# Gathers paced by their own landings, and alternate tiles of seven half-width steps on the two sides of the array, in a recommendation tower

### Which function is being tuned?

```python
e  = stack([tbl_f[ids[:, f]] for f in range(32)], axis=1)      # 512 x 32 x 16
xk = x0 = e
for W in (W0, W1, W2):                                         # hk = 32, 64, 64 -> 64
    xk = relu(einsum('bmd,bhd,mhk->bkd', x0, xk, W))
    outs.append(sum(xk, axis=2))
h = concatenate(outs + [dense_ctx], axis=1)                    # 512 x 208
y = relu(relu(h @ W_top1 + b_top1) @ W_top2 + b_top2) @ W_top3
```

### What was edited?

There are two parts. Gathers 9 to 47 lose every wait on TensorE's progress and on spreads; instead gathers 11, 14, 17, ... 47 each wait until the gather in front has landed. Gathers from 48 on keep their waits.

Seven narrow steps (`PAIRED`) contract each tile whole, 512 columns in one matmul, alternately into partitions 0 to 63 and 64 to 127 of the bank, so that each side holds the sum of every other tile. ScalarE copies the bank to SBUF (`fold`), two matmuls with a stacked pair of identities add the sides and put the column halves where they were (`join`), and the ReLU follows. The join stands one item behind the step's last contraction in TensorE's list.

```diff
-PACED = {12: 1, 13: 2, 14: 4, 17: 5, ..., 46: 33, 47: 34, 48: 36, ...}
+PACED = {48: 36, 49: 37, 51: 38, ...}
-BEHIND_SPREAD = {10: 1, 11: 3, 15: 4, 24: 5, 26: 6, 36: 7, 43: 8, 45: 9, 55: 10, 61: 11, 80: 12, 85: 13, 93: 14}
-AFTER_ROW = (8,)
+BEHIND_SPREAD = {10: 1, 55: 10, 61: 11, 80: 12, 85: 13, 93: 14}
+AFTER_ROW = (8, 11, 14, 17, 20, 23, 26, 29, 32, 35, 38, 41, 44, 47)
+PAIRED = [(2, 0), (1, 1), (1, 2), (2, 1), (2, 2), (1, 3), (2, 3)]
...
+    for step in PAIRED:
+        at = max(i for i, item in enumerate(program) if item[0] == step and item[1] in ("v", "p")) + 2
+        program.insert(at, (step, "join", 0))
...
+            def fold(step):
+                j = JOINED.index(step)
+                contracted(step)
+                if j:
+                    act.wait_ge(joined, j)
+                nc.scalar.activation(folds[:, :], acc[:, ORDER.index(step) % 2, :], ACT.Copy).then_inc(folded, 1)
...
                 for j, (kt, z) in enumerate(pieces):
+                    if step in PAIRED:
+                        side = tiles_of(step).index(kt)
+                        last = nc.tensor.matmul(acc[side % 2 * HID:(side % 2 + 1) * HID, ORDER.index(step) % 2, 0:cols],
+                                                w_sb[layer][:, kt, :], z,
+                                                start=side < 2, stop=side >= HHALF * TILES - 2)
+                        continue
...
+            def join(step):
+                half = BLOCKS[step[1]][2] // 2
+                pe.wait_ge(folded, JOINED.index(step) + 1)
+                for ab in range(2):
+                    last = nc.tensor.matmul(acc_of(step, ab), pairs_sb[:, :], folds[:, ab * half:(ab + 1) * half],
+                                            start=True, stop=True)
+                last.then_inc(joined, 1)
```

More of the change, by code:

```diff
@@ L87 @@
     (0, 1, 0, 2), (1, 7): (3, 4, 0), (0, 8): (8,)}
-PACED = {12: 1, 13: 2, 14: 4, 17: 5, 18: 6, 19: 7, 20: 8, 22: 9, 24: 11, 25: 14, 26: 15, 28: 16, 29: 17, 30: 18,
[5 rows of a table removed]
-BEHIND_SPREAD = {10: 1, 11: 3, 15: 4, 24: 5, 26: 6, 36: 7, 43: 8, 45: 9, 55: 10, 61: 11, 80: 12, 85: 13, 93: 14}
-AFTER_ROW = (8,)
+PACED = {48: 36, 49: 37, 51: 38, 53: 40, 54: 41, 56: 43, 57: 44, 59: 45, 60: 46, 61: 47, 62: 48, 63: 49, 64: 51, 67:
[3 rows of a table added]
+BEHIND_SPREAD = {10: 1, 55: 10, 61: 11, 80: 12, 85: 13, 93: 14}
+AFTER_ROW = (8, 11, 14, 17, 20, 23, 26, 29, 32, 35, 38, 41, 44, 47)
+PAIRED = [(2, 0), (1, 1), (1, 2), (2, 1), (2, 2), (1, 3), (2, 3)]
 TURN_LEAD, TURN_STEP = 4, 1
@@ L298 @@
 TENSOR = tensor_program()
-ORDER = sorted(BEGUN, key=lambda step: max(i for i, (of, who, u) in enumerate(TENSOR) if of == step))
+ORDER = sorted(BEGUN, key=lambda step: max(i for i, (of, who, u) in enumerate(TENSOR) if of == step and who != "join"))
 POOLS = [(step, u) for step in BEGUN for u in range(len(pool_units(step)))]
@@ L318 @@
 SPREADS = [(step, g) for step, who, g in TENSOR if who == "spread"]
+JOINED = [step for step, who, g in TENSOR if who == "join"]
 WAVES = [(step, g) for step, who, g in TENSOR if who == "wave"]
@@ L358 @@
 SUMS_AFTER, SUMS_LAST = sum_places()
-RELU_LAG, SPREAD_LAG, RELAY_LAG, OWN_LEAD = PAIR, PAIR, 9 * PAIR, 2 * PAIR
+RELU_LAG, JOIN_LAG, SPREAD_LAG, RELAY_LAG, OWN_LEAD = PAIR, PAIR, PAIR, 9 * PAIR, 2 * PAIR
 def scalar_program():
@@ L367, in scalar_program @@
     for step in BEGUN:
-        due.append((COLUMNS[vectors_to(step)] + RELU_LAG, "relu", step, 0))
+        if step in PAIRED:
+            due.append((COLUMNS[vectors_to(step)] + RELU_LAG, "fold", step, 0))
+        due.append((COLUMNS[vectors_to(step)] + (JOIN_LAG if step in PAIRED else 0) + RELU_LAG, "relu", step, 0))
         for g in range(HHALF if step[0] else 0 if burst(step) else 1):
@@ L381, in scalar_program @@
                 due.append((max(free, first - OWN_LEAD), "put", step, g))
-    puts, late = sorted((item for item in due if item[1] != "relu"), key=lambda item: FACTORS.index(item[2:])), 0
+    relus = [item for item in due if item[1] in ("fold", "relu")]
+    puts, late = sorted((item for item in due if item not in relus), key=lambda item: FACTORS.index(item[2:])), 0
     for k, (at, *work) in enumerate(puts):
@@ L386, in scalar_program @@
         puts[k] = (late, *work)
-    due = [item for item in due if item[1] == "relu"] + puts
+    due = relus + puts
     return [work for _, *work in sorted(due, key=lambda item: item[0])]
@@ L394, with cin_dlrm @@
 assert [step for what, step, g in SCALAR if what == "copy"] == COPIED
-def cin_dlrm(nc, table, ids, first_row, unit, turned, across, w0a, w0b, w0c, w1, w2, wt1, bt1, wt2,
+def cin_dlrm(nc, table, ids, first_row, unit, pairs, turned, across, w0a, w0b, w0c, w1, w2, wt1, bt1, wt2,
              bt2, wt3, wt1_dense, dense, out):
@@ L427, in cin_dlrm @@
         unit_sb = sb("unit_sb", [P, P])
+        pairs_sb = sb("pairs_sb", [P, HID])
+        folds = sb("folds", [P, N])
         turned_sb = sb("turned_sb", [P, L0TILES, P])
@@ L470, in cin_dlrm @@
         pz_ready, pz_used = sem("pz_ready"), sem("pz_used")
+        folded, joined = sem("folded"), sem("joined")
         relu_done, sums_done = sem("relu_done"), sem("sums_done")
@@ L559, in _ @@
             sp.dma_start(across_sb[:, :], across).then_inc(unit_in, 16)
+            sp.dma_start(pairs_sb[:, :], pairs).then_inc(unit_in, 16)
             sp.dma_start(w0a_sb, w0a).then_inc(w0_in, 16)
@@ L891, in copy_hidden, with contracted @@
                                      ACT.Copy).then_inc(hidden_copied, 1)
-            def relu(step):
-                n = ORDER.index(step)
+            def contracted(step):
                 act.wait_ge(vz_used, vectors_to(step))
@@ L897, in relu @@
                     act.wait_ge(pz_used, pools_used_to(step))
+            def fold(step):
[4 more added lines that the diff above has]
+                nc.scalar.activation(folds[:, :], acc[:, ORDER.index(step) % 2, :], ACT.Copy).then_inc(folded, 1)
+            def relu(step):
+                n = ORDER.index(step)
+                if step in PAIRED:
+                    act.wait_ge(joined, JOINED.index(step) + 1)
+                else:
+                    contracted(step)
                 if n >= RRING:
@@ L928, in _ @@
                     copy_hidden(step, g)
+                elif what == "fold":
+                    fold(step)
                 else:
@@ L1028, in contract, with tiles_of @@
                 last.then_inc(vz_used if who == "v" else pz_used, 1)
+            def tiles_of(step):
+                out = []
+                for of, who, u in TENSOR:
+                    if of == step and who == "v":
+                        g, t, nt = vector_units(step)[u]
+                        out += [g * TILES + t + j for j in range(nt)]
+                    elif of == step and who == "p":
+                        g, t = pool_units(step)[u]
+                        out.append(g * TILES + t)
+                return out
+            def join(step):
[5 more added lines that the diff above has]
+                last.then_inc(joined, 1)
             def top1_first(m):
@@ L1045, in top1_half @@
                                         start=False, stop=(m + ab) % 2 == 1)
-            pe.wait_ge(unit_in, 48)
+            pe.wait_ge(unit_in, 64)
             for _ in range(WARMING):
@@ L1062, in _ @@
                     spread(step)
+                elif who == "join":
+                    join(step)
                 else:
@@ L1176 @@
         "table": table, "ids": ids, "first_row": first_row, "unit": unit.reshape(P, P),
+        "pairs": np.tile(np.eye(HID, dtype=np.float32), (2, 1)),
         "turned": turned.reshape(P, L0TILES, P), "across": across.reshape(P, P),
```

### What did one profiled run look like?

The page is one execution under the profiler, slowest core; times in us unless marked ns, Lnnn a source line. Parts: engine busy times, 40 slices in busy tenths (PEclk is TensorE's granted clock), DMA queues, the critical chain, the costliest instruction groups (busy, mean ns, idle before and its releaser), DMA issues.

```text
span 333.7 us, 4669 instructions
## 1 busy us (share of the span) xinstructions
PE 304.5 (91%) x1798; PEld 124.3 (37%) x1798; DVE 281.5 (84%) x172; ACT 49.3 (15%) x70; POOL 246.0 (74%) x195
## 2 busy tenths in 40 slices
PE   0298899989997989899999999999999999999997
PEld 0254455544443443233333333333333333333334
DVE  0039698899999999999999999999998979999110
ACT  1010002020111210110222201120231012020011
POOL 5666778777777897899979978979979487659200
PEclk9997999999999999999999999999999999999999
DMA  6274865657769989696999797924899985230000
GB/s 184 73 197 118 227 193 156 201 133 247 241 193 292 331 298 298 186 327 205 318 294 340 250 314 220 300 26 165 297 385 329 306 243 126 49 95 0 2 0 0
DMA packets 34160, 68.09 MB, mean 204 GB/s; under 512 B 5722, under 2 KB 14938, under 8 KB 34138
## 3 DMA queue, kind: packets, MB, share of 16 engines
q1 hardware_dynamic: 23418, 56.77, 51.2%
q10 hardware_dynamic: 6624, 9.96, 10.2%
q0 software_dynamic: 4096, 1.06, 3.6%
HBM read 55.51 MB, written 2.03 MB: 172 GB/s over the span
## 4 chain that ended last, share of the span: by engine, by line
PE 70%; DVE 12%; DMA 7%; issue 6%; POOL 4%; SPq 1%; DVEq 0%; ACT 0%
PE acc L1025 59%; DVE vz L791 12%; DMA fields_sb<-fields 4%; POOL gathered L705 4%; PE factor L955 2%; PE acc L1021 2%; PE factor L1037 2%; DMA gathered<-in_table,index 1%; PE factor L992 1%; PE factor L1032 1%; DMA fields<-gathered 1%; PE factor L1044 1%; DMA first_sb<-in_first_row 1%; PE acc L1037 1%; PE factor L969 0%
## 5 line engine op out<-in xcount | busy, mean ns | idle before, releaser
L791 DVE TENSOR_TENSOR vz<-fields_sb,factor 128x1024 f32<-128x1024 f32 (+3 forms) x113 | 230.2, 2089 | 9.4 <-PE factor L955 5.8
L1025 PE MATMUL acc<-vz,w_sb 128*64 128x512 f32 (+1 forms) x1232 | 227.3, 506 | 11.1 <-DVE vz L791 9.1
L705 POOL DMA_INDIRECT gathered<-in_table,index x128 | 121.6, 950 | 43.2 <-issue 28.1
L1025 PEld LDWEIGHTS acc<-vz,w_sb 128*64 128x64 f32 x1232 | 85.9, 139 | 136.3 <-issue 91.4
L732 POOL TENSOR_TENSOR pz<-fields_sb,hidden 128x1024 f32<-128x1024 f32 (+1 forms) x52 | 118.0, 2295 | 18.5 <-DMA hidden<-relu_out 9.6
L1025 PE MATMUL acc<-pz,w_sb 128*64 128x512 f32 (+1 forms) x208 | 50.6, 579 | 0.0
L907 ACT ACTIVATE relu_out<-acc 128x512 f32<-128x512 f32 (+1 forms) x30 | 15.3, 512 | 151.9 <-PE acc L1025 120.0
L876 ACT ACTIVATE factor<-hidden 128x1024 f32<-128x1024 f32 (+1 forms) x23 | 20.2, 880 | 64.9 <-DMA hidden<-relu_out 29.5
L791 DVE TENSOR_TENSOR vz<-rotated,factor 128x2048 f32<-128x2048 f32 x12 | 26.9, 2278 | 0.1
L1025 PEld LDWEIGHTS acc<-pz,w_sb 128*64 128x64 f32 x208 | 14.4, 137 | 29.5 <-issue 24.7
L841 DVE TENSOR_REDUCE feats<-relu_out 128x32 f32<-128x512 f32 (+1 forms) x30 | 17.1, 570 | 7.0 <-ACT relu_out L907 6.9
(11 more groups left out here) (37 smaller groups left out, 63.5 us busy)
## 6 DMA issues: line engine op xcount, KB each, us to landing
fields_sb<-fields SPq DMA_DIRECT2D x48, 512.0 KB, 5.5
rotated<-fields SPq DMA_DIRECT2D x24, 512.0 KB, 6.2
fields_sb<-fields SPq DMA_DIRECT2D x32, 256.0 KB, 3.9
hidden<-relu_out ACTq DMA_DIRECT2D x30, 256.0 KB, 5.8
own<-fields SPq DMA_DIRECT2D x6, 512.0 KB
gathered<-in_table,index POOLq DMA_INDIRECT x128, 4.3
hidden<-relu_out ACTq DMA_DIRECT2D x16, 128.0 KB, 4.5
fields<-gathered SPq DMA_DIRECT2D x6, 256.0 KB, 3.6
```

The costliest lines, as they stand in the source:

```text
L705: nc.gpsimd.indirect_dma_start(gathered[:, pair % GRING, j, :], None, table, bass.IndirectOffsetOnAxis(ap=index[:, i:i + 1], axis=0)).then ...
L791: nc.vector.tensor_tensor(vz[:, at:at + nt, 0:cols].rearrange("p t (a n) -> p t a n", n=half), src[:, t:t + nt, col:col + cols].rearrange( ...
L1025: last = nc.tensor.matmul(acc_of(step, ab), w_sb[layer][:, kt, :], z[:, ab * half:(ab + 1) * half], start=start and j == 0, stop=stop and ...
```

### What were the times without the change?

| what | value |
|---|---|
| time, median of 3 runs | 335.68 us (335.31 to 337.73) |
| profiled execution's own time, and its span | 335.47 us, 333.7 us |
| PE (TensorE matmul) busy | 304.5 us (91%), 1,798 instructions |
| DVE (VectorE) busy | 281.5 us (84%) |
| POOL (GpSimd) busy | 246.0 us (74%) |
| ACT (ScalarE) busy | 49.3 us (15%) |
| chain that ended last | PE 70%, DVE 12%, DMA 7%, issue 6%, POOL 4% |
| gathers, issue to landing, median of 128 | 4.3 us |
| POOL issuing gathers (L705) | 121.6 us busy, 43.2 us idle before them |
| contraction of vz (L1025) | 227.3 us busy, 1,232 instructions |

### What did the forecast say?

Two engines, VectorE and TensorE, were taken to share the limit, with the gathers deciding: pairing zero, overlapping stalls +7 us at quiet landings, up to 12 more at median landings, taken as +9. Predicted 344.5 us, range 336 to 356.

### Did it help?

Run time went up by 6.6%.

The changed kernel takes 357.58 us (median of 10 runs, 355.36 to 359.81) against 335.65 us for the kernel before (10 runs); the ratio is 1.0659, with a 95% interval of 1.0622 to 1.0695. The forecast was 344.5 us with a range of 336 to 356: the direction was right, the size less than half of what was measured.

A forecast was written before the change was run, and what follows sets the result against it.

The forecast's parts named there:

- the prediction's sum: Up to gather 31: sixteen gaps of 1.25 us, seven of 2.63, about 1 us of small products; 7 us late, taken as +9.
- Time lost early is not won back: From about 70 us VectorE makes products without a pause, PE busy 9.30 of 10 us, so earlier losses stay.
- A landing wait costs at least 1.4 us: Gathers 11 to 29: a gather waiting for a landing starts 2.63 us after its forerunner, a free one 1.25 us.
- The prediction's larger price: Gather landing waits: a median landing of 4.3 instead of 2.5 us would add up to 1.8 us each, 12 us more.
- Gather 31 decides: Block 3's last gather starts at 54.5 instead of 47.27 us, 7 us late, delaying block 2's tile loads and so VectorE.
- Block 2's narrow product slips and stalls TensorE: The product behind gather 33 slips from 50.89 to about 59.6 us; TensorE wants it at 54.66; overlaps the other stall.
- The pairing counts as zero, give or take 2 us: At seven step ends, an extra ScalarE copy and two joining matmuls, about 1.5 us latency each, mostly behind other work.
- Half of the weight loads go, and gain nothing: In TensorE's narrow steps half the weight loads go, but they overlap matmuls; a pair of tiles takes as long as before.
- The strongest way to the other side: Freed gathers run ahead, landings near 2.4 us, block 2's loads not limiting, early VectorE idle shrinks: 333 us; over 1% faster 0.12.

### Why the prediction had the direction right and less than half of the size

The main cause of the loss is the time that GpSimd spends waiting for landings between gathers 11 and 47. It delays the rows of the wide blocks and everything behind them in GpSimd's list, and all kernels but the one with freely running gathers need 266 to 269 us from the last gather of the first wide block (gather 47) on. That gather starts at 89.99 instead of 69.45 us, 20.5 us later, and the profiled execution is 22.1 us longer. With the thirteen new landing waits taken away and the rest of the change left in, the kernel took 339.57 us instead of 357.58: they cost 18.0 us. The paired contraction alone took 339.42 us against 335.84 for the kernel before: 3.6 us. Together that is 21.6 of the measured 21.9 us. Set against the prediction's sum: it priced the waits up to gather 31 at 9 us, and the landing waits on gathers 11 to 32 cost 10.9; it had nothing for the waits behind, which cost 7.0, and zero for the pairing, which cost 3.6.

Which of GpSimd's late works hands the lateness on, the rows of the wide blocks or its own narrow products, no run separates: both stand in one list and come late by the same amount. What is shown is where it has all arrived: a run of six wide VectorE products starts at 150.69 instead of 128.49 us, and from its start to the end every kernel tried needs 206.8 to 207.6 us.

Point by point:

- *Time lost early is not won back.* Held. With landing waits on the first part alone (gathers 11 to 32) the kernel took 350.28 us, on the second part alone (35 to 47) 346.43 us. Over the 339.4 us of the pairing alone that is 10.9 and 7.0 us, together 17.9 of the 18.0 us of all of them, about 1.4 us a wait on average in either part. The prediction drew the line at about 70 us; with the later waits alone VectorE stood still for it between 95 and 112 us, and that wasn't won back either.
- *A landing wait costs at least 1.4 us, since the one seen before the change spaced two gathers by 2.63 instead of 1.25 us.* Held as a bound, and 0.8 us too small as a size. The seven gaps with a wait ahead of gather 31 were 2.6 to 3.9 us, 3.43 us on average: most landings took longer than the quiet 2.4 us. Gather 31 came 12.3 us late where the sum said 7 and the estimate 9. The prediction's larger price, a median landing of 4.3 us in the kernel before, was measured with three or four gathers in flight (4.3 over 1.25 us, an estimate); with the waits the median fell to 3.5 us.
- *Gather 31 decides, because block 2's field tiles wait behind it.* This step failed, and it is the largest part of the miss. The chain it names is not there after the change: the profile shows no wait of VectorE for block 2's field tiles, whose loads are issued from 66.07 us; their first products start at 79.11 us, behind a TensorE that waited for block 2's narrow product on GpSimd. And the sum ended at gather 31 although six more waits follow (32, 35, 38, 41, 44, 47), and they put another 8.2 us between gather 31's slip and gather 47's. The prediction never asked what those six do to block 4. They hold up block 4's rows; its copy to DRAM and its operands then hold up block 3's field tiles in the load queue, for which VectorE waits three times between 110 and 118 us. The five waits from 35 on, tried without the earlier ones, cost 7.0 us with no stall before 95 us that the pairing alone doesn't have.
- *Block 2's narrow product slips and stalls TensorE.* It did: from 50.89 to 64.33 us, where the prediction had 59.6, and TensorE idled 5.02 us. But it didn't set the end. With this product and block 3's moved ahead in GpSimd's order, block 3's tiles loaded ahead of block 4's rows and all landing waits kept, VectorE started its last narrow product ahead of the wide steps 7.7 us sooner, then waited 4.68 us for block 5's tiles and 3.15 us more for a TensorE that waited for block 5's narrow product on GpSimd; the kernel took 359.98 us, with gather 47 another 2.4 us later. The visible stalls were where the lateness showed, not where it came from.
- *The pairing counts as zero, give or take 2 us, since its latencies lie behind other work.* Failed, by less: 3.6 us alone, and 2.7 us beside the landing waits (357.58 against 354.87 us without the pairing). The copy and the join take 0.60 and 0.63 us, together 1.23 against the 1.5 us allowed. What was missed is the order: the join stands behind one more contraction in TensorE's list, so ahead of the wide steps the ReLU started 3.44 us after the copy, and the copy of a wide step's factor stood behind that ReLU in ScalarE's list. VectorE idled 1.75 us there. That this one wait and the 2.1 us of slips ahead of it make up the 3.6 us is read from the timelines; no run took them apart.
- *Half of the weight loads go, and gain nothing.* Held: weight-load time fell from 124.3 to 114.5 us over the whole program, and nothing was gained. With the pairing alone the contractions of VectorE's narrow tiles kept TensorE busy for 77.6 us (58.1 in whole tiles, 19.5 in halves) against 74.4 us before. Eight tiles took 4.46 us in 16 instructions of 512 columns and 4.21 us in 32 of 256.
- *The strongest way to the other side: gathers freed of TensorE's progress run ahead and shrink early idle.* Freed gathers did run ahead once nothing waited for a landing (gather 47 at 67.53 us), and the kernel took 339.57 us, as with the old pacing (339.42 us). Nothing was to be won there.

The Trainium skill, in "DMA: Bandwidth & Descriptors", section "Anatomy of one DMA — SWDGE (gpsimd) path", puts a GpSimd-issued transfer at a fixed 2.0 us plus its bytes over 436,000 per us, and says that the fixed part is mostly the wait for completion. For the 8,192 bytes of one gather that is an estimate of 2.02 us; the chain of the kernel after shows 2.3 to 3.7 us from issue to landing, so the lowest landing is 0.25 us above that estimate, and the others are up to 1.7 us above it. All gathers have one size, so how the cost goes with size no run here shows.

### What carries over to other kernels?

A wait for a transfer's landing, put into a stream of small transfers that otherwise overlap, costs landing time less issue interval at every wait, and it adds up when the stream has no spare rate behind it. Here thirteen waits put gather 47 22.5 us later than without them (89.99 against 67.53 us) and cost the kernel 18.0 us; the rest was slack. Follow the stream to the last transfer that carries such a wait and ask what needs that one, rather than stopping at the first consumer that the chain of waits names. An extra stage at a step's end is priced by what stands behind it in each in-order engine's list, not by its own length.

### What did the runs show of the hardware?

A landing of a 128-row gather took 2.4 us while little else was loading (12.49 to 14.85 us) and up to 3.68 us among the field loads. With the field loads moved in between, one wait for a landing held GpSimd for 3.77 us. Spacing gathers lowered their median landing from 4.3 to 3.5 us without making the sequence faster.

In starved stretches TensorE's clock was lower: between 60 and 70 us, after the change, PE was busy 5.16 of 10 us, with one pause of 5.02 us, and the mean granted clock was 0.66 of full speed, between the levels of 1.2 and 2.4 GHz. In the same stretch of the kernel before PE was busy 9.70 us at a clock of 1.00, and after the change it was back at 1.00 for 80 to 90 us with PE busy 9.09 us. What that added to the loss wasn't measured by itself. It can't have added anything behind the start of the six wide products, from where all kernels need the same time.
